# SyncE issues every first load in the order of need, table ids are read from memory into registers, and TensorE multiplies zeros at the start

## The chip, the cores and the metric

The kernel runs on one NeuronCore of one Trainium2 chip. The metric is the device time of one execution in microseconds (us); lower is better. A profiled execution gives the rows that are quoted here; its times count from the first instruction of the span.

## The reference

The input `x` has 8 batches of 256 tokens and 1024 features. Four layers follow one another, each added to its own input. All layers multiply 1024 features by a 1024 x 1024 matrix.

```python
x = x + einsum('bsi,boi->bso', x, L0_weight[id0[b]])                  # layer 0: a matrix of its own for each batch
x = x + einsum('bti,oi->bto', x, W1) + b1 + 2 * (x @ A1[id1[b]]) @ B1[id1[b]]   # layer 1: shared matrix, rank-16 branch
x = x + einsum('bsi,oi->bso', x, W2) + b2 + coeff[b] * (x @ (2 * mask[b] - 1))  # layer 2: shared matrix plus a mask of each batch
x = x + einsum('bsd,od->bso', x, W3) + b3 + (x @ A3[id3[b]].T) @ B3[id3[b]].T   # layer 3: shared matrix, rank-16 branch
```

`id0`, `id1` and `id3` are small integer inputs that pick a table entry for each batch.

## The kernel before

**Tiling.** The batches are worked in 4 pairs. A pair's activations lie transposed in eight tiles of 128 features x 512 columns (256 tokens of each batch). Every fp32 operand is split into a high part (ScalarE copies it to fp32r: `act_hi`, `w_hi`) and a low part (VectorE subtracts the high part: `act_lo`, `w_lo`), and TensorE multiplies three times for one product (lines 556 to 558): hi x hi, hi x lo, lo x hi.

**Units.** A weight unit is 128 output features x 1024 inputs, 512 KB, 4 KB in each partition. Four slots hold units (`raw`, `w_hi`, `w_lo`; `RING = 4`). Layers 0 and 2 have a matrix for each batch: unit u serves batch u % 2, 16 units a layer, 24 matmuls of 256 columns each. Layers 1 and 3 are shared: 8 units, 24 matmuls of 512 columns each. A phase is one layer of each kind, a pair has two phases; a phase begins with `own_first_group` on TensorE. Layer 0's result tile o needs units 2o and 2o + 1, is added up on VectorE by `sum_tile` (lines 405 and 408) and then split again for the next layer.

**Who issues what.** SyncE (SP) runs ahead through one queue in program order. `load_pair` loads the ids of the pair by DMA into `pair_ids` and waits for them, reads two ids into registers (`table_rows`, line 184), issues the 16 units of layer 0 (line 162; unit u + 4 only after VectorE has split unit u: `after_split`), reads two more ids, issues 18 small DMAs for the rank-16 branch (`load_lora`, lines 171 and 174), then the units of layer 1, and so on. Only in the first pair GpSimd (POOL) also loads the 4 MB of `w2` (line 231), one unit whenever a unit from the 13th on has been split. ScalarE issues the first pair's eight `x` tiles, five at once and three after the ids have been seen.

**The start.** ScalarE and VectorE split `x` tiles 0 to 4, unit 0, `x` tiles 5 to 7, then units 1, 2, 3. `w_ready` counts the split units (from an initial 4), `units_done` the units TensorE has finished with, `tile_drained` the result tiles added up; `own_group` waits for `tile_drained` before it writes a bank again.

Of the kernel before, what the change touches and what calls it, by code (L numbers as in the profile page):

```python
# [62 lines left out]

LORA_AFTER = 3

FIRST_AT_ONCE = 5
FIRST_SPLIT = 5


def build(nc, x, ids, coeff, w0, w1, w2, w3, mask, b1, b2, b3, a1, a3, lb1, lb3, out):  # L70
    with ExitStack() as ctx:
        def sb(name, shape, dt):
            return ctx.enter_context(nc.sbuf_tensor(name, shape, dt))

        def sem(name):
            return ctx.enter_context(nc.semaphore(name))
# [21 lines left out]
        pair_ids = sb("pair_ids", [1, 3 * PAIR], I32)  # L98
# [3 lines left out]
        ids_loaded = sem("ids_loaded")  # L102
# [3 lines left out]
        first_loaded = [sem(f"first_loaded{k}") for k in range(KT)]  # L106
        w2_loaded = sem("w2_loaded")
        warm_ready = sem("warm_ready")
        lora_loaded = sem("lora_loaded")
# [20 lines left out]
        ids_seen = sem("ids_seen")  # L130
        pair_entered = sem("pair_entered")
        block = ctx.enter_context(nc.Block())

        def tile(buf, o):
            return buf[:, bass.ds(o * N, N)]

        def slot(buf, s):
            return buf[:, s * UNIT:(s + 1) * UNIT]

        def stacked(b):  # L140

# [7 lines left out]
        @block.sync  # L149
        def _(sp):  # L150
            def after_split(p, u):

                sp.wait_ge(w_ready, PAIR_UNITS * p + u + 1)

            def after_merge(p, u):

                sp.wait_ge(merged_ready, OWN_UNITS * p + u - RING - PHASE_UNITS + 1)

            def load_group(p, g, base, buf, free, src_of):
                for j in range(RING):  # L160
                    free(p, base + RING * g + j)
                    sp.dma_start(slot(buf, j), src_of(j)).then_inc(raw_loaded[j], 16)  # L162

            def pick(table, i):
                return table[bass.ds(i, 1), :, :].rearrange("a p n -> (a p) n")

            def load_lora(p, half, a_ids, a_table, b_table):

                sp.wait_ge(lora_ready, 2 * p + half + 1)
                for b in range(PAIR):  # L170
                    sp.dma_start(lora_a_raw[:, b * KT * RANK:(b + 1) * KT * RANK],  # L171
                                 pick(a_table, a_ids[b])).then_inc(lora_loaded, 16)
                    for g in range(2 * STACK):
                        sp.dma_start(lora_b_raw[g * RANK:(g + 1) * RANK, b * D:(b + 1) * D],  # L174
                                     pick(b_table, a_ids[b])).then_inc(lora_loaded, 16)

            def load_pair(p, last):

                sp.dma_start(pair_ids[:, :], ids[bass.ds(p, 1), :]).then_inc(ids_loaded, 16)
                sp.wait_ge(ids_loaded, 16 * (p + 1))  # L180
                sp.sem_inc(ids_seen, 1)

                def table_rows(kind, entries):
                    return [sp.value_load(pair_ids[0:1, PAIR * kind + b:PAIR * kind + b + 1],  # L184
                                          min_val=0, max_val=entries - 1) for b in range(PAIR)]

                rows = table_rows(0, w0.shape[0] // OT)
                with sp.Fori(0, OWN_GROUPS) as g:
                    load_group(p, g, 0, raw, after_split,
                               lambda j: pick(w0, rows[j % PAIR] * OT + 2 * g + j // 2))  # L190
                load_lora(p, 0, table_rows(1, a1.shape[0]), a1, lb1)
                with sp.Fori(0, OT // RING) as g:
                    load_group(p, g, OWN_UNITS, raw, after_split, lambda j: pick(w1, RING * g + j))

                def mask_unit(g):
                    return lambda j: pick(mask, (PAIR * p + j % 2) * OT + 2 * g + j // 2)

# [13 lines left out]

            with sp.Fori(0, PAIRS - 1) as p:
                load_pair(p, False)
            load_pair(PAIRS - 1, True)
# [28 lines left out]
        def _(act):  # L243
# [24 lines left out]
            def first_hi(k):  # L268

                act.wait_ge(first_loaded[k], 16)  # L270
                nc.scalar.activation(tile(act_hi[0], k), tile(resid, k), ACT.Copy).then_inc(act_hi_ready, 1)

            def next_input_hi(p, k):

# [74 lines left out]
                shared_layer(p, 3, last)  # L349


            for k in range(FIRST_AT_ONCE):
                act.dma_start(tile(resid, k), x[k, :, :]).then_inc(first_loaded[k], 16)

            act.wait_ge(warm_ready, 1)
            nc.scalar.activation(warm[:, 1:2], warm[:, 0:1], ACT.Copy)
            for k in range(FIRST_SPLIT):
                if k == 2:

                    act.wait_ge(ids_seen, 1)  # L360
                    for later in range(FIRST_AT_ONCE, KT):
                        act.dma_start(tile(resid, later), x[later, :, :]).then_inc(first_loaded[later], 16)
                first_hi(k)
            weight_hi(0, 0, 0)
            for k in range(FIRST_SPLIT, KT):
                first_hi(k)
            for u in range(1, RING):
                weight_hi(0, u, u)
            with act.Fori(0, PAIRS - 1) as p:
                pair(p, False)  # L370
            pair(PAIRS - 1, True)
# [3 lines left out]
        def _(dve):  # L375
# [156 lines left out]
            for k in range(FIRST_SPLIT):  # L532
                input_lo(0, k, tile(resid, k))
            weight_lo(0, 0, 0)
            for k in range(FIRST_SPLIT, KT):
                input_lo(0, k, tile(resid, k))
            for u in range(1, RING):
                weight_lo(0, u, u)
            with dve.Fori(0, PAIRS - 1) as p:
                pair(p, False)  # L540
            pair(PAIRS - 1, True)
# [3 lines left out]
        def _(pe):  # L545
# [33 lines left out]
            def own_first_group(f):  # L579
# [15 lines left out]
                unit_split(f, 3)  # L595
                unit(3, range(KT)).then_inc(units_done, 1)

            def low_rank(f):
# [26 lines left out]
            with pe.Fori(0, PHASES) as f:  # L625
                own_first_group(f)
                with pe.Fori(1, OWN_GROUPS) as g:
                    own_group(f, g)

# [6 lines left out]
                for o in range(2, OT):  # L636
# [12 lines left out]
                            low_rank_out(done)  # L649
                    if o >= LORA_AFTER:  # L650
                        low_rank_out(o)


# [42 lines left out]
```

## Time and profile before

| | |
|---|---|
| median of 3 runs | 787.01 us (785.88 to 787.5) |
| span of the profiled execution, first to last instruction | 784.1 us |
| median less span | 2.9 us |
| TensorE busy | 766.3 us, 98% of the span, 4992 matmuls |
| VectorE, ScalarE, GpSimd busy | 536.2, 362.6, 19.7 us |
| bytes moved | 131.24 MB, mean 167 GB/s |

The profile gives for its own execution the span and no other time, so what lies around the span is taken as the 2.9 us between it and the median. A matmul's end is modelled, so a TensorE that is 98% busy isn't one at its peak; the start-to-start distance of the matmuls says how fast they go.

### The profile page before, as it was taken

How to read it: one execution, taken by the hardware profiler on the slowest of the kernel's cores; microseconds unless marked ns; L12 is line 12 of the kernel's file. 1: busy time of each engine (PE TensorE's matmuls, PEld its weight loads, DVE VectorE, ACT ScalarE, POOL GpSimd, SP SyncE). 2: the span in 40 equal slices, each digit the busy share in tenths (PEclk: the TensorE clock that was granted, in tenths of full speed). 3: DMA queues.
4: the chain of work that ended last, by engine and by line, in shares of the span. 5: the costliest groups of instructions: out<-in, count | busy, mean ns of one | idle time of the engine just before them, and what ended most of it. 6: DMA issues, size and time to landing. Idle time of an engine off the chain costs nothing.

```text
span 784.1 us, 14165 instructions
## 1 busy us (share of the span) xinstructions
PE 766.3 (98%) x4992; PEld 704.6 (90%) x4992; DVE 536.2 (68%) x593; ACT 362.6 (46%) x426; POOL 19.7 (3%) x40
## 2 busy tenths in 40 slices
PE   2999999999999999999999999999999999999998
PEld 2998889988999889998899988999889998899886
DVE  5767779854586687975457667897456775799631
ACT  5435457541354455743234445664324444576410
POOL 1011000001000000000100000000010000000000
PEclk9999999999999999999999999999999999999999
DMA  7688534543666443553556634464275563445311
GB/s 256 226 223 324 178 115 160 168 161 106 242 189 219 138 156 107 168 186 121 198 188 188 222 108 160 134 209 149 63 273 168 168 214 99 169 144 184 107 54 54
DMA packets 43028, 131.24 MB, mean 167 GB/s; under 512 B 6664, under 2 KB 8712, under 8 KB 43016
## 3 DMA queue, kind: packets, MB, share of 16 engines
q1 hardware_dynamic: 38664, 118.51, 45.8%
q0 software_dynamic: 3200, 10.50, 3.9%
q10 hardware_dynamic: 1152, 2.10, 0.8%
q14 instruction: 9, 0.07, 0.0%
q8 instruction: 3, 0.05, 0.0%
HBM read 122.70 MB, written 8.39 MB: 167 GB/s over the span
## 4 chain that ended last, share of the span: by engine, by line
PE 94%; DMA 2%; SPq 1%; DVE 1%; issue 1%; ACT 0%; DVEq 0%; ACTq 0%
PE bank L556 29%; PE bank L557 29%; PE bank L558 29%; PE bank L606 4%; DMA raw<-w_dram 2%; PE bank L616 2%; SPq L174 1%; DVE w_lo L377 0%; DMA pair_ids<-ids_dram 0%; ACT w_hi L249 0%; SPq L184 0%; SPq L162 0%; DVE resid L405 0%; DVE resid L408 0%; SPq L171 0%
## 5 line engine op out<-in xcount | busy, mean ns | idle before, releaser
L556 PE MATMUL bank<-act_hi,w_hi 128*128 128x256 f32 (+1 forms) x1536 | 490.7, 319 | 14.6 <-DVE w_lo L377 14.4
L557 PE MATMUL bank<-act_lo,w_hi 128*128 128x256 f32 (+1 forms) x1536 | 490.3, 319 | 0.0
L558 PE MATMUL bank<-act_hi,w_lo 128*128 128x256 f32 (+1 forms) x1536 | 489.7, 319 | 0.0
L556 PEld LDWEIGHTS bank<-act_hi,w_hi 128*128 128x128 f32 x1536 | 293.6, 191 | 33.8 <-DVE w_lo L377 14.4
L558 PEld LDWEIGHTS bank<-act_hi,w_lo 128*128 128x128 f32 x1536 | 293.6, 191 | 20.3
L557 PEld LDWEIGHTS bank<-act_lo,w_hi 128*128 128x128 f32 x1536 | 293.8, 191 | 18.1
L377 DVE TENSOR_TENSOR w_lo<-raw,w_hi 128x1024 fp32r<-128x1024 f32 x128 | 156.0, 1223 | 132.8 <-ACT w_hi L249 132.0
L249 ACT ACTIVATE w_hi<-raw 128x1024 fp32r<-128x1024 f32 x128 | 134.5, 1056 | 221.4 <-PE bank L558 195.3
L265 ACT ACTIVATE act_hi<-resid 128x512 fp32r<-128x512 f32 (+1 forms) x96 | 60.7, 632 | 135.5 <-DVE resid L411 96.1
L411 DVE SCALAR_TENSOR_TENSOR resid<-bank,bias,resid 128x512 f32<-128x512 f32 (+1 forms) x96 | 70.4, 748 | 56.0 <-PE bank L616 48.5
L377 DVE TENSOR_TENSOR act_lo<-resid,act_hi 128x512 fp32r<-128x512 f32 (+1 forms) x104 | 71.1, 686 | 17.7 <-ACT act_hi L265 11.2
L388 DVE SCALAR_TENSOR_TENSOR merged<-raw,coeff_sb,w_sb 128x1024 f32<-128x1024 f32 x64 | 81.2, 1278 | 0.3
L377 DVE TENSOR_TENSOR w_lo<-merged,w_hi 128x1024 fp32r<-128x1024 f32 x64 | 78.0, 1219 | 2.9 <-ACT w_hi L260 2.9
L260 ACT ACTIVATE w_hi<-merged 128x1024 fp32r<-128x1024 f32 x64 | 67.0, 1048 | 13.1 <-PE bank L558 13.1
L253 ACT ACTIVATE raw<-raw 128x1024 f32<-128x1024 int32 x64 | 66.1, 1045 | 0.0
L405 DVE TENSOR_TENSOR resid<-bank,act_hi 128x512 f32 (+1 forms) x32 | 22.0, 689 | 13.8 <-PE bank L558 13.8
L606 PE MATMUL bank<-act_lo,lora_a 128*128 128x256 f32 x128 | 31.1, 283 | 0.0
L606 PE MATMUL bank<-act_hi,lora_a 128*128 128x256 f32 x128 | 31.0, 283 | 0.0
L236 POOL DMA_DIRECT2D out_dram<-resid x24 | 13.0, 540 | 506.5 <-DVE resid L411 502.2
L606 PEld LDWEIGHTS bank<-act_lo,lora_a 128*128 128x128 f32 x128 | 24.5, 192 | 0.3
L606 PEld LDWEIGHTS bank<-act_hi,lora_a 128*128 128x128 f32 x128 | 24.5, 191 | 0.3
L408 DVE TENSOR_TENSOR resid<-resid,act_lo (+1 forms) x32 | 22.2, 692 | 3.3
(21 smaller groups left out, 159.3 us busy)
## 6 DMA issues: line engine op xcount, KB each, us to landing
raw<-w_dram SPq DMA_DIRECT2D x128, 512.0 KB, 4.0
raw<-mask_dram SPq DMA_DIRECT2D x64, 512.0 KB, 3.4
lora_b_raw<-lb_dram SPq DMA_DIRECT2D x128, 64.0 KB, 2.2
merged<-x_dram SPq DMA_DIRECT2D x24, 256.0 KB, 3.2
out_dram<-resid POOLq DMA_DIRECT2D x24, 256.0 KB, 2.4
w_sb<-w_dram POOLq DMA_DIRECT2D x8, 512.0 KB, 6.0
resid<-x_dram ACTq DMA_DIRECT2D x8, 256.0 KB, 5.9
out_dram<-resid SPq DMA_DIRECT2D x8, 256.0 KB, 2.1
```

Of the source, the lines that this page charges most:

```text
L249: nc.scalar.activation(slot(w_hi, s), slot(raw, s), ACT.Copy).then_inc(w_hi_ready, 1)
L253: nc.scalar.activation(slot(raw, s), slot(raw_mask, s), ACT.Copy, scale=2.0, bias=-1.0).then_inc(sign_ready, 1)
L260: nc.scalar.activation(slot(w_hi, s), slot(merged, s), ACT.Copy).then_inc(w_hi_ready, 1)
L265: nc.scalar.activation(tile(act_hi[(layer + 1) % 2], o), tile(resid, o), ACT.Copy).then_inc(act_hi_ready, 1)
L377: return nc.vector.tensor_tensor(dst, src[0], src[1], ALU.subtract)
L388: nc.vector.scalar_tensor_tensor(slot(merged, s), slot(raw, s), coeff_sb[:, bass.ds(PAIR * p + b, 1)], w2_sb[:, bass.ds(o * UNIT, UNIT)], ...
L408: nc.vector.tensor_tensor(tile(resid, o), tile(resid, o), tile(act_lo[0], o).bitcast(F32), ALU.add).then_inc(tile_drained, 1)
L411: nc.vector.scalar_tensor_tensor(tile(resid, o), banks[bank][:, :], bias[:, bass.ds((layer - 1) * OT + o, 1)], tile(resid, o), ALU.add, AL ...
L556: nc.tensor.matmul(out_ap, hi, x_hi, start=(k == 0), stop=False)
L557: nc.tensor.matmul(out_ap, hi, x_lo, start=False, stop=False)
L558: last = nc.tensor.matmul(out_ap, lo, x_hi, start=False, stop=(close and k == KT - 1))
L606: last = nc.tensor.matmul(banks[LORA_BANK][:, cols], a, part[:, k * N + b * TOKENS:k * N + (b + 1) * TOKENS], start=(k == 0 and i == 0), s ...
```

## The change

- SyncE issues all first loads. The first pair's `x` goes as eight DMAs instead of eight, but each now covers two feature tiles and one batch (128 partitions x 2 rows of 1 KB): batch 0's four, then unit 0 in two halves, unit 2 (batch 0), batch 1's four, then units 1 and 3 (batch 1).
- `pair_ids` and its DMA and wait are gone for all pairs. `table_rows` now reads the ids straight from their tensor in device memory.
- ScalarE and VectorE split by batch in the same order. All four first units and all input tiles are announced to the steady loops at once, when the last is split (`dve.sem_inc(w_ready, RING)`).
- TensorE first multiplies zeros, 14 matmuls of 512 columns into the bank of the rank-16 branch, and then works the first four units in the order 0, 2, 1, 3 in a copy of the group made for the purpose; the rest of the first phase is a second copy of the loop's body.

```diff
-            def load_pair(p, last):
-
-                sp.dma_start(pair_ids[:, :], ids[bass.ds(p, 1), :]).then_inc(ids_loaded, 16)
-                sp.wait_ge(ids_loaded, 16 * (p + 1))
-                sp.sem_inc(ids_seen, 1)
+            def first_input(b):
+                for j in range(FIRST):
+                    sp.dma_start(two_tiles(resid, j, b), x[2 * j:2 * j + 2, :, b * TOKENS:(b + 1) * TOKENS].rearrange(
+                        "k p n -> p k n")).then_inc(first_loaded[b][j], 16)
+
+            def load_pair(p, first, last):
 
                 def table_rows(kind, entries):
-                    return [sp.value_load(pair_ids[0:1, PAIR * kind + b:PAIR * kind + b + 1],
+                    return [sp.value_load(ids[bass.ds(p, 1), PAIR * kind + b:PAIR * kind + b + 1],
                                           min_val=0, max_val=entries - 1) for b in range(PAIR)]
 
+                if first:
+                    first_input(0)
                 rows = table_rows(0, w0.shape[0] // OT)
-                with sp.Fori(0, OWN_GROUPS) as g:
+                if first:
+
+                    half = UNIT // 2
+                    for h, loaded in enumerate((first_weights_loaded, raw_loaded[0])):
+                        sp.dma_start(raw[:, h * half:(h + 1) * half],
+                                     pick(w0, rows[0] * OT)[:, h * half:(h + 1) * half]).then_inc(loaded, 16)
+                    sp.dma_start(slot(raw, 2), pick(w0, rows[0] * OT + 1)).then_inc(raw_loaded[2], 16)
+                    first_input(1)
+                    for j in (1, 3):
+                        sp.dma_start(slot(raw, j), pick(w0, rows[1] * OT + j // 2)).then_inc(raw_loaded[j], 16)
+                with sp.Fori(1 if first else 0, OWN_GROUPS) as g:
...
             nc.vector.memset(warm[:, 0:1], 0.0).then_inc(warm_ready, 1)
+            nc.vector.memset(lora_h[:, :].bitcast(F32), 0.0).then_inc(warm_ready, 1)
...
+            for j in range(FIRST):
+                first_lo(j, 0)
+            for h in range(2):
+                dve.wait_ge(first_weights_hi, h + 1)
+                cols = slice(h * UNIT // 2, (h + 1) * UNIT // 2)
+                minus_hi(w_lo[:, cols], (raw[:, cols], w_hi[:, cols].bitcast(F32))).then_inc(first_weights_ready, 1)
+            for n, s in enumerate((2, 1, 3)):
+                if n == 1:
+                    for j in range(FIRST):
+                        first_lo(j, 1)
+                dve.wait_ge(first_weights_hi, 3 + n)
+                minus_hi(slot(w_lo, s), (slot(raw, s), slot(w_hi, s).bitcast(F32))).then_inc(first_weights_ready, 1)
+            dve.wait_ge(first_weights_ready, 5)
+            dve.wait_ge(first_ready, PAIR * FIRST)
+            dve.sem_inc(w_ready, RING)
+            dve.sem_inc(act_ready, KT)
...
+            def first_group():
+
+                for s in (0, 2, 1, 3):
+                    cols = batch_cols[s % PAIR]
+                    bank = banks[s // PAIR][:, cols]
+                    if s:
+                        pe.wait_ge(first_weights_ready, {2: 3, 1: 4, 3: 5}[s])
+                    for k in range(KT):
+                        if s == 0 and k % (KT // 2) == 0:
+                            pe.wait_ge(first_weights_ready, k // (KT // 2) + 1)
+                        if s < 2 and k % 2 == 0:
+                            pe.wait_ge(first_ready, FIRST * s + k // 2 + 1)
+                        last = products(s, bank, cols, 0, range(k, k + 1))
...
+            pe.wait_ge(warm_ready, 2)
+            for i in range(WARM_MATMULS):
+                nc.tensor.matmul(banks[LORA_BANK][:, :], lora_h[:, 0:P], lora_h[:, :], start=True, stop=True)
```

**SyncE's queue at the start of the program, before.** `pair_ids` is the small table of the pair's ids on the chip, `raw` a weight slot.

```order
L179 DMA pair_ids<-ids_dram 1x6
L180 ISA
L184 TENSOR_LOAD pair_ids
L184 ISA x2
L184 TENSOR_LOAD pair_ids
L184 ISA x2
L188 UNCONDITIONAL_BRANCH
L188 ISA
L162 ISA
L162 DMA raw<-w_dram 128x1024
```

**The same place now.** `resid` receives the input; `ids_dram_ptr` is the address of the ids' tensor.

```order
L183 DMA resid<-x_dram 128x2x256 x4
L189 TENSOR_LOAD ids_dram_ptr
L189 TENSOR_LOAD ids_dram
L189 ISA x2
L189 TENSOR_LOAD ids_dram_ptr
L189 REGISTER_ALU
L189 TENSOR_LOAD ids_dram
L189 ISA x2
L199 ISA
L199 DMA raw<-w_dram 128x512
L199 ISA
L199 DMA raw<-w_dram 128x512
```

Four input DMAs stand ahead of the first weights, and two loads to a register that read the chip's own table have become four, two of an address and two of an id.

**SyncE's queue between the units of layer 0 and those of layer 1, before.**

```order
L184 TENSOR_LOAD pair_ids
L184 ISA x2
L184 TENSOR_LOAD pair_ids
L184 ISA x2
L169 ISA
L171 ISA
L171 DMA lora_a_raw<-a_dram 128x128
L174 DMA lora_b_raw<-lb_dram 16x1024 x8
```

**The same place now.**

```order
L189 TENSOR_LOAD ids_dram_ptr
L189 REGISTER_ALU
L189 TENSOR_LOAD ids_dram
L189 ISA x2
L189 TENSOR_LOAD ids_dram_ptr
L189 REGISTER_ALU
L189 TENSOR_LOAD ids_dram
L189 ISA x2
L175 ISA
L175 DMA lora_a_raw<-a_dram 128x128
L178 DMA lora_b_raw<-lb_dram 16x1024 x8
```

Here too four loads stand where two stood, ahead of the rank-16 DMAs and of layer 1's units; the same holds in the middle of each pair, and at the head of each pair, where the DMA of the ids is gone.

**VectorE's first instructions now** (`act_lo` and `w_lo` are the low parts of input and weights).

```order
L550 MEMSET warm 128x1
L551 MEMSET lora_h 128x512
L399 TENSOR_TENSOR act_lo<-resid,act_hi 128x2x256 x4
L399 TENSOR_TENSOR w_lo<-raw,w_hi 128x512 x2
L399 TENSOR_TENSOR w_lo<-raw,w_hi 128x1024
L399 TENSOR_TENSOR act_lo<-resid,act_hi 128x2x256 x4
L399 TENSOR_TENSOR w_lo<-raw,w_hi 128x1024 x2
```

Before, five whole tiles stood ahead of unit 0, three behind it and then three units. Now the last split of the start is that of unit 3, and `w_ready` moves only behind it.

## Rows read from the trace of the kernel before

**Rows 1.** The page: span, busy time, the chain that ended last

```profile
PE 766.3 (98%) x4992; PEld 704.6 (90%) x4992; DVE 536.2 (68%) x593; ACT 362.6 (46%) x426; POOL 19.7 (3%) x40
...
PE 94%; DMA 2%; SPq 1%; DVE 1%; issue 1%; ACT 0%; DVEq 0%; ACTq 0%
```

**Rows 2.** Who waited for whom on TensorE, whole span (us in total, times, longest)

```profile
PE bank L556 <- DVE act_lo L377: 0.2, 1, 0.2
```

**Rows 3.** The chain that ended last, 0 to 40 us (start us, us, what)

```profile
5.49 6.49 DMA raw<-w_dram
12.00 1.06 ACT w_hi L249
13.09 1.24 DVE w_lo L377
```

**Rows 4.** The start in stretches: busy us of each engine, clock, DMA share, GB/s

```profile
2.00:4.00 2.00, 0.00 (x0) 0.00 (x0) 0.00 (x0) 0.75 (x1) 1.76 (x4) 1.00 0.80 261
4.00:6.00 2.00, 0.00 (x0) 0.00 (x0) 0.71 (x2) 1.77 (x4) 0.00 (x0) 1.00 0.70 87
6.00:8.00 2.00, 0.00 (x0) 0.00 (x0) 0.59 (x1) 0.36 (x1) 0.00 (x0) 1.00 0.86 309
...
12.00:14.00 2.00, 0.00 (x0) 0.00 (x0) 0.91 (x1) 2.00 (x3) 0.00 (x0) 1.00 1.04 414
14.37:18.17 3.80, 3.80 (x18) 3.80 (x18) 3.80 (x5) 3.09 (x4) 0.00 (x0) 1.00 0.61 210
18.17:27.50 9.33, 9.33 (x79) 9.33 (x79) 6.25 (x8) 3.70 (x4) 0.00 (x0) 1.00 0.69 227
```

**Rows 5.** Splits of the first input (lines 271, 377): ns min/median/max

```profile
L271 ACT ACTIVATE act_hi<-resid x8: 612/614/631, 4.6 to 14.0; 128x512 fp32r<-128x512 f32 x8
L377 DVE TENSOR_TENSOR act_lo<-resid,act_hi x8: 684/688/693, 5.3 to 15.4; 128x512 fp32r<-128x512 f32 x8
```

**Rows 6.** Weight loads of line 162, whole span

```profile
L162 SPq DMA_DIRECT2D raw<-w_dram x128: 327/333/455, 5.5 to 735.1; - x128
...
DMA to landing us min/median/max: 3.1/3.5/9.3
```

**Rows 7.** Register loads of line 184, whole span; SyncE's wait for the ids

```profile
L184 SPq TENSOR_LOAD <-pair_ids x24: 261/273/617, 3.6 to 704.9; - x24
...
SPq L181 <- DMA pair_ids<-ids_dram: 6.6, 4, 2.0
```

**Rows 8.** SyncE, ScalarE, VectorE, TensorE around layer 1, first pair

```profile
53.55 2.37 SPq L162 DMA_DIRECT2D raw<-w_dram  x4
...
59.87 1.06 ACT L249 ACTIVATE w_hi<-raw 128x1024 fp32r<-128x1024 f32 x1 [6.55 <-DMA raw<-w_dram]
...
62.12 0.28 PE L558 MATMUL bank<-act_hi,w_lo 128*128 128x256 f32 x1
62.32 0.49 PE L556 MATMUL bank<-act_hi,w_hi 128*128 128x512 f32 x1
```

**Rows 9.** The chain that ended last, 54 to 71 us

```profile
54.92 8.68 DMA raw<-w_dram
...
70.30 0.50 PE bank L556
```

**Rows 10.** The same place in the second pair: ScalarE

```profile
242.56 1.06 ACT L249 ACTIVATE w_hi<-raw 128x1024 fp32r<-128x1024 f32 x1 [1.82 <-PE bank L558]
...
248.38 1.06 ACT L249 ACTIVATE w_hi<-raw 128x1024 fp32r<-128x1024 f32 x1 [3.40 <-PE bank L558]
```

**Rows 11.** Head of the second pair: SyncE

```profile
188.28 0.29 SPq L179 DMA_DIRECT2D pair_ids<-ids_dram  x1
192.20 2.40 SPq L162 DMA_DIRECT2D raw<-w_dram  x4
```

**Rows 12.** TensorE's clock at the end of the span, by stretches

```profile
780.85:782.70 1.85, 0.00 (x0) 0.00 (x0) 0.75 (x1) 0.00 (x0) 0.00 (x0) 1.00 0.11 41
782.80:784.10 1.30, 0.00 (x0) 0.00 (x0) 0.00 (x0) 0.00 (x0) 0.00 (x0) 0.52 0.31 117
```

More of the change, by code:

```diff
@@ L64 @@
 LORA_AFTER = 3
-FIRST_AT_ONCE = 5
-FIRST_SPLIT = 5
+FIRST = KT // 2
+WARM_MATMULS = 14
 def build(nc, x, ids, coeff, w0, w1, w2, w3, mask, b1, b2, b3, a1, a3, lb1, lb3, out):
@@ L105, in build @@
         stage_loaded = [sem(f"stage_loaded{s}") for s in range(STAGE)]
-        first_loaded = [sem(f"first_loaded{k}") for k in range(KT)]
+        first_loaded = [[sem(f"first_loaded{b}_{j}") for j in range(FIRST)] for b in range(PAIR)]
+        first_weights_loaded = sem("first_weights_loaded")
+        first_weights_hi = sem("first_weights_hi")
+        first_weights_ready = sem("first_weights_ready")
+        first_hi_ready = sem("first_hi_ready")
+        first_ready = sem("first_ready")
         w2_loaded = sem("w2_loaded")
@@ L127, in build @@
         results_stored = sem("results_stored")
-        ids_seen = sem("ids_seen")
         pair_entered = sem("pair_entered")
@@ L138, in slot, with two_tiles @@
             return buf[:, s * UNIT:(s + 1) * UNIT]
+        def two_tiles(buf, j, b):
+            return buf[:, j * 2 * N:(j + 1) * 2 * N].rearrange("p (k b n) -> p k b n", k=2, b=PAIR)[:, :, b, :]
         def stacked(b):
@@ L210, in load_pair @@
                             stage_loaded[k % STAGE], 16)
-            with sp.Fori(0, PAIRS - 1) as p:
-                load_pair(p, False)
-            load_pair(PAIRS - 1, True)
+            load_pair(0, True, False)
+            with sp.Fori(1, PAIRS - 1) as p:
+                load_pair(p, False, False)
+            load_pair(PAIRS - 1, False, True)
             for o in range(OT):
@@ L266, in result_hi, with first_hi, first_weights_half @@
                                      ACT.Copy).then_inc(act_hi_ready, 1)
-            def first_hi(k):
-                act.wait_ge(first_loaded[k], 16)
-                nc.scalar.activation(tile(act_hi[0], k), tile(resid, k), ACT.Copy).then_inc(act_hi_ready, 1)
+            def first_hi(j, b):
+                act.wait_ge(first_loaded[b][j], 16)
+                nc.scalar.activation(two_tiles(act_hi[0], j, b), two_tiles(resid, j, b), ACT.Copy).then_inc(
+                    first_hi_ready, 1)
+            def first_weights_half(h):
+                act.wait_ge((first_weights_loaded, raw_loaded[0])[h], 16)
+                cols = slice(h * UNIT // 2, (h + 1) * UNIT // 2)
+                nc.scalar.activation(w_hi[:, cols], raw[:, cols], ACT.Copy).then_inc(first_weights_hi, 1)
             def next_input_hi(p, k):
@@ L349, in pair @@
                 shared_layer(p, 3, last)
-            for k in range(FIRST_AT_ONCE):
-                act.dma_start(tile(resid, k), x[k, :, :]).then_inc(first_loaded[k], 16)
             act.wait_ge(warm_ready, 1)
             nc.scalar.activation(warm[:, 1:2], warm[:, 0:1], ACT.Copy)
[L357 to L368, printed above, removed]
+            for j in range(FIRST):
+                first_hi(j, 0)
+            for h in range(2):
+                first_weights_half(h)
+            act.wait_ge(raw_loaded[2], 16)
+            nc.scalar.activation(slot(w_hi, 2), slot(raw, 2), ACT.Copy).then_inc(first_weights_hi, 1)
+            for j in range(FIRST):
+                first_hi(j, 1)
+            for s in (1, 3):
+                act.wait_ge(raw_loaded[s], 16)
+                nc.scalar.activation(slot(w_hi, s), slot(raw, s), ACT.Copy).then_inc(first_weights_hi, 1)
+            act.sem_inc(w_hi_ready, RING)
+            act.sem_inc(act_hi_ready, KT)
             with act.Fori(0, PAIRS - 1) as p:
@@ L531, in _, with first_lo @@
             dve.sem_inc(lora_ready, 1)
[L532 to L538, printed above, removed]
+            def first_lo(j, b):
+                dve.wait_ge(first_hi_ready, FIRST * b + j + 1)
+                minus_hi(two_tiles(act_lo[0], j, b),
+                         (two_tiles(resid, j, b), two_tiles(act_hi[0], j, b).bitcast(F32))).then_inc(first_ready, 1)
+            for j in range(FIRST):
+                first_lo(j, 0)
+            for h in range(2):
+                dve.wait_ge(first_weights_hi, h + 1)
+                cols = slice(h * UNIT // 2, (h + 1) * UNIT // 2)
+                minus_hi(w_lo[:, cols], (raw[:, cols], w_hi[:, cols].bitcast(F32))).then_inc(first_weights_ready, 1)
+            for n, s in enumerate((2, 1, 3)):
+                if n == 1:
+                    for j in range(FIRST):
+                        first_lo(j, 1)
[5 more added lines that the diff above has]
+            dve.sem_inc(act_ready, KT)
             with dve.Fori(0, PAIRS - 1) as p:
@@ L596, in own_first_group @@
                 unit(3, range(KT)).then_inc(units_done, 1)
+            def first_group():
[10 more added lines that the diff above has]
+                        last = products(s, bank, cols, 0, range(k, k + 1))
+                        if s == 3 and k == 0:
+                            last.then_inc(units_done, 1)
+                    if s != 2:
+                        last.then_inc(units_done, 1)
             def low_rank(f):
@@ L624, in _, with phase_rest @@
             pe.sem_inc(units_done, RING)
-            with pe.Fori(0, PHASES) as f:
-                own_first_group(f)
+            pe.wait_ge(warm_ready, 2)
+            for i in range(WARM_MATMULS):
+                nc.tensor.matmul(banks[LORA_BANK][:, :], lora_h[:, 0:P], lora_h[:, :], start=True, stop=True)
+            def phase_rest(f):
                 with pe.Fori(1, OWN_GROUPS) as g:
@@ L651, in _ @@
                         low_rank_out(o)
+            first_group()
+            phase_rest(0)
+            with pe.Fori(1, PHASES) as f:
+                own_first_group(f)
+                phase_rest(f)
 def kernel(x, itok_B_3_7, itok_B_0_23, condB_coeff, itok_B_6_15, mask_Bx4096x4096_ik1, L0_cond_weight,
```

2 lines of the change are left out of this document (removed).

## The prediction, made blind

> **What bounds the kernel now.** The page comes first: TensorE is busy 98% of the span and holds 94% of the chain that ended last [rows 1]. The list of waits then shows how little it waits once it runs: past the start there is one wait, of 0.2 us [rows 2]. So the time is the moment at which TensorE starts, plus 4992 matmuls at their own pace, plus the tail, and a change pays only where it moves the start or makes a wait. The chain of the start says what TensorE waited for: the first weight unit is issued at 5.49, lands 6.49 us later, is split in 1.06 and 1.24 us [rows 3], and the first matmul begins at 14.37 [rows 4]. The stretches add two things. From 14.37 to 18.17 there are 18 matmuls, 0.211 us each (256 columns at 1.2 GHz); from 18.17 to 27.50 there are 79, 0.118 us each, near what 2.4 GHz makes of it [rows 4]. The clock column reads 1.00 in both, so at the start the pace is to be believed, not the column. Starting slow costs 3.80 - 18 x 0.118 = 1.7 us. And the DMA engines move 261 GB/s from 2 to 4, only 87 from 4 to 6, then 309, then about 410 [rows 4].
>
> Then the place where the one wait stands. In the first pair layer 1's first unit is issued at 53.55, behind two register loads and 18 small DMAs of the rank-16 branch. It reaches ScalarE at 59.87, after 6.55 us without work there; TensorE's last matmul of layer 0 starts at 62.12 and the next at 62.32 [rows 8]. A little later the chain goes through a weight load of 8.68 us and ends in TensorE's wait at 70.30 [rows 9]. This place has no slack in the first pair: what SyncE loses before it, TensorE loses, unless the DMA engines give it back.
>
> **The change, part by part.** *The unknown* is t, the time of one register load from device memory; the trace has none. The nearest row below is the same instruction reading the chip's own table, 0.27 us median [rows 7]. Above, the small DMA that fetched the ids from the same tensor held SyncE for up to 2.0 us, 6.6 / 4 = 1.65 in the mean [rows 7]. It has descriptors and a write to confirm, which a register load has not, so t is nearer the lower row: I take 0.6 us, twice it and a bit, and keep 0.27 and 2.0. The address loads count the same, so two ids cost 4t.
>
> *When the first weights land.* SyncE's first issue stays near 1.0 us. Four input DMAs at about 0.45 us with the gap between them (0.33 to 0.46 each [rows 6]) end at 2.9. Register work between load and issue takes about 1.0. The first half unit is issued at 3.9 + 4t. A whole unit lands 3.1 us after its issue on idle engines [rows 6]; 0.52 MB at 410 GB/s are 1.3 of that, half of it 0.65, so the half lands 2.5 us after its issue: at 6.4 + 4t = 8.8. The bytes set another floor: batch 0's 1.05 MB and the half's 0.26 MB. By the stretches 0.7 MB have moved by 6.0 and 1.05 by 7.1 [rows 4]; with 0.65 for the half and 0.6 from last byte to landing, plus 0.15 for pieces of 1 KB, this floor is 8.5. So 8.8 it is, as against 11.98 now.
>
> *What TensorE does with it.* Half a unit is split in 0.6 and 0.7 us, as an input tile of the same 512 columns was [rows 5], so real work starts near 10.2, 4.1 us earlier. But it can't keep that. From the landing of the first half another 0.26 + 0.52 MB of weights at 410 GB/s (1.9 us), batch 1's 1.05 MB (3.0 at about 350), and 1.05 MB of weights (2.6) must come, so the last unit lands 7.5 us later, at 16.3. Its splits end at 18.7 (1.06 + 1.23 + handoffs). Only then does `w_ready` move, and SyncE may refill slot 0: before, the refill followed the split of unit 0 alone, at 14.3. The refill lands 3.2 later at 21.9, is split by 24.2, and VectorE adds up result tile 0 behind it (two instructions of 0.69) by 25.7. TensorE's second group, which writes the same bank, begins there. Four units of 24 matmuls take 11.5 us, so TensorE would be through at 21.7 had it never waited; it waits about 1.3 us for unit 1 and 2.6 us for the second group. Before, the second group began at 18.17 + 78 x 0.118 = 27.4, without a wait. **The start gains 27.4 - 25.7 = 1.7 us**, 1.95 at most by the floor of the bytes.
>
> *The zeros* need only VectorE's memset, and run from about 1.6 to 7.5 at the slow pace (14 x 0.43). They take TensorE time that nothing else wants. They save at most the 1.7 us of the slow start, but TensorE waits for splits twice behind it, and either pace reaches those waits in time (at the slow pace the first two units end some 1.7 us later, against a wait of 1.3). I book them at 0 to 0.4, taken as 0; without those waits they would be worth 1.7.
>
> *Layer 1 of the first pair.* SyncE reads 2 ids with 4t where it needed 2 x 0.27: it is later by X = 4t - 0.5 = 1.9 us. The lower bound of what TensorE loses is 0: the load that landed 6.3 us after its issue did so beside `w2` and rank-16 traffic, the median is 3.5 [rows 6, 8], and the gap lets `w2` get ahead. The upper bound is all of X. I take half, **0.9 us lost**.
>
> *The same place in pairs 2 to 4.* ScalarE's takes of new units step by 2.88 us from 242.56, so the next could have been at 245.4; it was at 248.38, and TensorE did not wait [rows 2, 10]. In the first pair the same lateness was 6.1 and just fitted [rows 8]. So some 3 us are free there, more than X up to t = 0.88. Cost 0. *Heads of pairs*: from the ids' DMA to the first issue 3.9 us pass now [rows 11], 4t + 1.0 after, less up to t = 0.73. Cost 0, covered by the ring of four units. *The second copy of the phase* adds instructions to fetch, not to execute; 0 to 0.3, taken as 0. *The tail* is untouched.
>
> **Sum.** 784.1 - 1.7 + 0.9 = 783.3 of span, with the 2.9 us around it 786.2; **786.2 us**, 0.1% under the median of 787.01. With 0.2% (1.6 us) as about what a measurement of this kernel can tell from no change, that is no change.
>
> The Trainium skill's page "DMA: Bandwidth & Descriptors", section "Latency and other measured facts", puts the floor of such a load at about 600 ns; by it the sum would be as above, and anything over the floor would make it worse. No row here shows it.
>
> **The rivals.**
>
> *Slow register loads: slower.* The place is SyncE's queue, twice in the first pair. Everything hangs on t: the start gives 4.05 - 4t, layer 1 takes (4t - 0.5) / 2, so the change turns at t = 0.72 us. At t = 1.0 the start gives 0 and layer 1 takes 1.75 to 3.5; pairs 2 to 4 exceed their 3 us by 0.5 each, 1.5 in all: 787.0 + 1.8 + 1.5 = 790.3. At the upper row, 2.0, it would be about +25 us. For it speaks that from 4 to 6 us, when the first loads run, the memory traffic crawls [rows 4]; against it, that the same instruction on the chip's own memory takes 0.27. Chance 0.25. The Trainium skill ("Runtime: NRT & Kernel Launch", section "The ~15µs preamble/postamble breakdown") speaks of some 1.3 us for such loads at launch, one round trip to device memory; by that it would be about 796. No row here shows it.
>
> *Cheap loads or a hidden delay: faster.* With t near 0.4, or with the delay before layer 1 wholly swallowed by lighter DMA traffic, the start's 1.95 stays: 785.1. For it speaks the 3.5 us median landing against the 6.3 of that place. Chance 0.27.
>
> *The clock falls in the new wait.* TensorE waits some 2.6 us before its second group. At the end of the span the granted clock was down to 0.52 by 782.8, 1.9 us after the last matmul [rows 12]. If it falls here, the second group starts at 1.2 GHz and costs 1.7 us: 787.9. For it speaks that row, against it that 96 matmuls stand directly ahead. The Trainium skill ("TensorE: Matmul & The Clock Gate", "HAM oscillation") has idle gaps bring the slow clock back, which is this rival. Chance 0.13.
>
> *The change does not do what it says*: TensorE's first real matmul is early by 4 us and none of it is undone, since the refill comes in time: 783 us. The counting of `w_ready` speaks against it. Chance 0.03, within the faster ones.
>
> **How the numbers follow.** The forecast, between 785.4 and 787.2, has 0.32. Faster by over 0.2% (under 785.4) are the cheap-load case and the last one: 0.30. Slower by over 0.2% (over 788.6) are slow loads and a part of the clock case on top of a lossy layer 1: 0.28. The rest, 0.42, is within. The range goes from 784.8, the full start gain with a little more, to 790.3, the slow loads of 1.0 us; slower loads still are left out with about 0.1, and as much below.
>
> **What the profile after would show.** Right: four register loads of about 0.6 us in a row; the first split half near 9 us; real matmuls from about 10.2, waits of TensorE of 1 to 3 us before the third unit it works and before the second group, the latter behind VectorE's lines of the first sum; at layer 1 of the first pair a wait of about 1 us, and none there in later pairs. Wrong: loads over 0.8 us, waits for `w_lo` at layer 1 in every pair, a slow pace behind the second wait, or a second group that begins well before 25.

## The result, and the profile after

The changed kernel takes 794.71 us (median of 4 runs, 794.36 to 795.86), the kernel before 786.69 us in the same comparison: ratio 1.0102, 95% interval 1.0088 to 1.0117. It is 8.0 us slower, outside the forecast range of 784.8 to 790.3. The profiled spans are 793.0 and 784.1 us, 8.9 apart. A run of the changed kernel takes 1.7 us more than its span (794.69 and 793.0); by the same 1.7 us the profiled execution of before took some 785.8 us (an estimate), near its fastest run of 785.88. So the rows put the loss up to 0.9 us higher than the medians do, and the 2.9 us that the forecast had around the span are in part this.

On the page of the changed kernel the busy shares are those of [rows 1], but the chain is not.

```profile
span 793.0 us, 14162 instructions
...
PE 80%; SPq 7%; DVE 4%; DMA 4%; issue 3%; ACT 2%; DVEq 0%; ACTq 0%
PE bank L593 25%; PE bank L594 25%; PE bank L595 25%; PE bank L662 4%; DMA raw<-w_dram 4%; SPq L178 3%; SPq L189 3%; PE bank L672 2%; DVE w_lo L399 2%; ACT w_hi L267 1%; DVE resid L427 1%; DVE resid L430 1%; SPq L183 0%; SPq L175 0%; SPq L166 0%
```

TensorE's share of the chain fell from 94% to 80%, and SyncE's queue rose to 7%, 3% of it in the new register loads of line 189. TensorE's waits, which were one of 0.2 us past the start [rows 2], are now these (us in total, times, longest):

```profile
PE bank L593 <- DVE w_lo L399: 8.3, 3, 4.0
PE bank L593 <- DVE resid L430: 3.2, 1, 3.2
...
PE bank L593 <- DVE act_lo L399: 0.7, 3, 0.3
```

The three waits for `w_lo` are the first split weights (4.0, after the zeros), unit 1 (0.9) and layer 1 in the first pair (3.3). Of those for `act_lo`, one is that of [rows 2], a little longer; the other two stand at layer 1 of pairs 2 and 3. The wait of 3.2 for a sum of line 430 is that of the second group.

To see where the time goes, the starts of the n-th real matmul are compared between two traces (zeros left out; 4992 matmuls, 24 to a unit, counted from 0). Each cell is how much later than before that matmul starts, in us of the span:

| n-th real matmul | 0 | 48 | 96 | 120 | 360 | 384 | 432 | 1152 | 1680 | last |
|---|---|---|---|---|---|---|---|---|---|---|
| place | first | unit 1 | second group | | | layer 1 | | layer 3 | layer 1, pair 2 | |
| changed kernel | -3.2 | -1.5 | 1.9 | 3.5 | 3.5 | 6.9 | 7.0 | 7.0 | 7.9 | 8.9 |
| direct_only | 0.2 | 0.7 | 0.7 | 0.7 | 0.7 | 4.2 | 5.3 | 5.3 | 6.0 | 7.4 |
| loads_early | -2.5 | -1.3 | 2.1 | 4.5 | 4.9 | 4.8 | 4.2 | 4.2 | 4.2 | 4.2 |
| release | -3.2 | -1.9 | -1.8 | -1.8 | -1.8 | 4.1 | 5.3 | 5.3 | 6.0 | 7.0 |
| ids_table | -3.7 | -3.8 | 0.4 | 1.8 | 1.8 | 3.2 | 3.2 | 3.2 | 3.2 | 3.2 |
| table_release | -4.1 | -4.0 | -3.9 | -3.9 | -3.9 | -4.0 | -4.6 | -4.6 | -4.6 | -4.6 |

The row of the changed kernel has four losses: 3.5 at the second group, 1.6 right behind it, 3.4 at layer 1 of the first pair, and 1.9 at layer 1 of pairs 2 to 4.

**The register loads.** Line 189 over the whole span (ns min/median/max of one):

```profile
L189 SPq TENSOR_LOAD <-ids_dram_ptr x24: 830/1116/1720, 2.9 to 715.8; - x24
L189 SPq TENSOR_LOAD <-ids_dram x24: 458/466/702, 4.3 to 716.7; - x24
```

The id takes 0.47 us against 0.27 from the chip's own table [rows 7]. The address ahead of it takes 1.12. So an id costs 1.59 us by the medians, 0.8 a load, where I had 0.6. The median hides a spread that depends on the place: of the four loads in a row, those at the start took 3.2 us together and those ahead of layer 1 in the first pair 4.0 (addresses of 1.71 and 1.31).

**The start**, as the chain that ended last goes through it (start us, us, what):

```profile
0.88 0.43 SPq L183
...
2.90 1.40 SPq L189
4.32 0.52 SPq L189
...
7.05 0.38 SPq L199
...
10.72 7.27 DMA raw<-w_dram
18.01 1.07 ACT w_hi L388
19.10 1.23 DVE w_lo L399
20.32 1.24 DVE w_lo L399
...
21.89 3.67 DMA raw<-w_dram
25.73 1.07 ACT w_hi L267
...
27.97 0.69 DVE resid L427
28.79 0.70 DVE resid L430
...
29.62 0.38 PE bank L593
```

This is the chain that the forecast named, in its order: loads, weights, splits of the last unit, refill, its split, the sum of tile 0, second group. The refill is issued at 21.89 where it was issued at 14.57 before; the second group starts at 29.62 and not at 27.68.

**The clock**, by stretches (columns as in [rows 4]: busy us and count of TensorE, weight loads, VectorE, ScalarE, GpSimd; clock, DMA share, GB/s):

```profile
9.60:11.10 1.50, 0.00 (x0) 0.00 (x0) 0.65 (x1) 1.15 (x2) 0.00 (x0) 0.50 0.62 157
11.20:16.30 5.10, 5.10 (x24) 5.10 (x25) 2.31 (x3) 2.52 (x5) 0.00 (x0) 0.50 1.02 349
25.90:29.31 3.41, 0.48 (x5) 0.28 (x3) 2.35 (x3) 1.95 (x2) 0.00 (x0) 1.00 0.96 347
29.62:33.10 3.48, 3.48 (x17) 3.48 (x18) 3.00 (x4) 2.74 (x3) 0.00 (x0) 0.55 0.82 227
```

The 14 matmuls of zeros ended at 7.2. Four idle microseconds later the first 24 real matmuls run at the pace of 1.2 GHz (5.10 us for 24, 0.21 each): the zeros bought nothing. The same happens at the second group: TensorE does almost nothing for 3.2 us, and the next 17 matmuls run at the slow clock. That is the 1.6 us between the cells of 96 and 120.

**Layer 1 in the first pair**, SyncE in order of time. The kernel before, beside [rows 8]:

```profile
42.35 0.33 SPq L162
...
44.26 0.33 SPq L171
```

The changed kernel:

```profile
45.85 0.33 SPq L166 DMA_DIRECT2D raw<-w_dram  x1
51.39 0.34 SPq L175 DMA_DIRECT2D lora_a_raw<-a_dram  x1
...
60.64 1.69 SPq L166 DMA_DIRECT2D raw<-w_dram  x3
```

and what TensorE and ScalarE make of it:

```profile
66.86 1.06 ACT L267 ACTIVATE w_hi<-raw 128x1024 fp32r<-128x1024 f32 x1 [10.03 <-DMA raw<-w_dram]
...
69.23 0.50 PE L593 MATMUL bank<-act_hi,w_hi 128*128 128x512 f32 x1 [3.32 <-DVE w_lo L399]
```

From the end of the last unit's issue (46.18) to the first rank-16 DMA 5.2 us pass, where it was 1.6 before (42.68 to 44.26). ScalarE takes layer 1's first unit 6.2 us after its issue, as before (6.3), so the 3.6 us come through to TensorE nearly whole: a wait of 3.3.

### The profile page after: what moved, and what is told of

The parts are those of the page before. It is cut to its first block, busy times and chain, and to the rows that moved or that the text cites. A ratio compares the mean times of both kernels' runs of the same rounds, so it can differ in the third digit from the quotient of the medians.

```text
span 793.0 us, 14162 instructions
## 1 busy us (share of the span) xinstructions
PE 775.7 (98%) x5006; PEld 710.6 (90%) x5006; DVE 536.6 (68%) x595; ACT 362.9 (46%) x427; POOL 19.7 (2%) x40
## 4 chain that ended last, share of the span: by engine, by line
PE 80%; SPq 7%; DVE 4%; DMA 4%; issue 3%; ACT 2%; DVEq 0%; ACTq 0%
PE bank L593 25%; PE bank L594 25%; PE bank L595 25%; PE bank L662 4%; DMA raw<-w_dram 4%; SPq L178 3%; SPq L189 3%; PE bank L672 2%; DVE w_lo L399 2%; ACT w_hi L267 1%; DVE resid L427 1%; DVE resid L430 1%; SPq L183 0%; SPq L175 0%; SPq L166 0%
## 5 line engine op out<-in xcount | busy, mean ns | idle before, releaser
L399 DVE TENSOR_TENSOR w_lo<-raw,w_hi 128x1024 fp32r<-128x1024 f32 (+1 forms) x129 | 156.1, 1215 | 145.6 <-ACT w_hi L267 139.2
L267 ACT ACTIVATE w_hi<-raw 128x1024 fp32r<-128x1024 f32 x124 | 130.1, 1056 | 224.7 <-PE bank L595 155.6
```

Source lines behind the costliest of these rows:

```text
L267: nc.scalar.activation(slot(w_hi, s), slot(raw, s), ACT.Copy).then_inc(w_hi_ready, 1)
L399: return nc.vector.tensor_tensor(dst, src[0], src[1], ALU.subtract)
```

## The experiments

All times are medians of the runs beside runs of the kernel before on the same chip; a ratio is given with its 95% interval. The matmul table above holds a row for five of the kernels.

**direct_only.** The kernel before with the loads alone.

```diff
-                sp.dma_start(pair_ids[:, :], ids[bass.ds(p, 1), :]).then_inc(ids_loaded, 16)
-                sp.wait_ge(ids_loaded, 16 * (p + 1))
                 sp.sem_inc(ids_seen, 1)
...
-                    return [sp.value_load(pair_ids[0:1, PAIR * kind + b:PAIR * kind + b + 1],
+                    return [sp.value_load(ids[bass.ds(p, 1), PAIR * kind + b:PAIR * kind + b + 1],
```

> The kernel before with one part of the change alone: the ids are read from device memory into registers, and the ids' DMA and its wait are gone. Theory (register loads in SyncE's queue): an id costs about 1.6 to 2.0 us (1.12 or more for the address, 0.47 for the id) where it cost 0.27. At the start the DMA's wait is saved and the loads cost as much: the first weights are issued at 5 to 6 us as before, start within 0.5 us of before. At layer 1 of the first pair SyncE is 3.5 us later and TensorE with it (a wait of 3 us or more there), pairs 2 to 4 lose 0.4 to 0.7 each: about 5.3 us in all, 792.0 us. Rival (the loss at layer 1 comes from the new order of the start or from the second copy of the phase): no loss there, 786.7 us.

Measured: 792.76 us, ratio 1.0074 (1.0057 to 1.0091). TensorE past the start, and the clock in the wait and behind it:

```profile
PE bank L554 <- DVE w_lo L375: 3.4, 1, 3.4
```

```profile
63.60:67.30 3.70, 0.81 (x4) 0.69 (x5) 2.13 (x3) 1.06 (x1) 0.53 (x1) 1.00 0.83 331
67.40:70.70 3.30, 3.30 (x10) 2.56 (x9) 2.35 (x4) 2.52 (x3) 0.00 (x0) 0.50 0.88 323
```

With nothing of the new start in it, the loss at layer 1 is there, 3.5 us, and that of pairs 2 to 4. The rival that put it down to the new start or the second copy of the phase falls. Here the clock fell in the wait at layer 1, which in the changed kernel's trace it did not. One thing was expected otherwise: the first weights are issued at 7.29 and not between 5 and 6, as one address load at the start took 2.36 us, though TensorE starts only 0.2 us later. The loads alone are three quarters of the change's loss (6.1 of 8.0 us).

**loads_early.** The changed kernel with the same loads in another place of SyncE's queue.

```diff
-                with sp.Fori(1 if first else 0, OWN_GROUPS) as g:
+                else:
+                    load_group(p, 0, 0, raw, after_split, lambda j: pick(w0, rows[j % PAIR] * OT + j // 2))
+                lora_rows = table_rows(1, a1.shape[0])
+                with sp.Fori(1, OWN_GROUPS) as g:
...
-                load_lora(p, 0, table_rows(1, a1.shape[0]), a1, lb1)
+                load_lora(p, 0, lora_rows, a1, lb1)
```

> The changed kernel, but the two ids of layer 1 are read from device memory behind the first four units of layer 0, where SyncE has nothing to do but wait, and not ahead of the rank-16 DMAs. Same number of loads, same instructions. Theory (it is SyncE's lateness ahead of layer 1): the 3.4 us in the first pair and 1.9 us in the others are gone, the start keeps its loss of 3.7: 789.4 us. Rival (memory traffic or instruction fetch makes layer 1's units late): stays at 794.7 us.

Measured: 789.08 us, ratio 1.0028 (1.0016 to 1.0040), on the mark. In its row of the table nothing is lost at layer 1 in any pair. So it isn't that ids are read from memory, but that SyncE does it at the one place where TensorE has no slack behind it. Its start was somewhat worse in the profiled execution: the first address load took 2.13 us, and behind the wait for the second group 28 matmuls ran at the slow clock. The longest address load of all traces is here too, 4.93 us, but at the head of the second pair (at 198 us), where it cost nothing.

```profile
L189 SPq TENSOR_LOAD <-ids_dram_ptr x24: 833/1012/4927, 2.9 to 711.2; - x24
```

**ids_table.** The changed kernel with the ids' DMA and table of before (the DMA issued ahead of the first input).

```diff
+                sp.dma_start(pair_ids[:, :], ids[bass.ds(p, 1), :]).then_inc(ids_loaded, 16)
                 if first:
                     first_input(0)
+                sp.wait_ge(ids_loaded, 16 * (p + 1))
+                sp.sem_inc(ids_seen, 1)
...
-                    return [sp.value_load(ids[bass.ds(p, 1), PAIR * kind + b:PAIR * kind + b + 1],
+                    return [sp.value_load(pair_ids[0:1, PAIR * kind + b:PAIR * kind + b + 1],
```

> The changed kernel with the ids fetched as before, by a DMA into a table on the chip (issued ahead of the first input), everything else as changed. Theory: layer 1 loses nothing in any pair (5.3 us back), and the first weights are issued near 5 instead of 7.05, so the second group starts about 1 us earlier but still behind the late refill and at the slow clock: span 6 us under the changed kernel's 793.0, about 788.5 us of time. Rival (loads are not what costs): 794.7 us.

Measured: 788.36 us, ratio 1.0022 (1.0001 to 1.0042), with runs from 785.7 to 792.32. The first weights are issued at 4.90, and the wait for the second group is still there:

```profile
PE bank L599 <- DVE w_lo L405: 4.3, 2, 3.0
PE bank L599 <- DVE resid L436: 3.9, 1, 3.9
```

At layer 1 of the first pair it lost 1.4 us that I had not expected: its first unit was taken 7.7 us after its issue there and not 6.3. Why that transfer was slower is not shown; with no slack at this place it goes into the time.

**zeros_gap.** The changed kernel with 12 more matmuls of zeros in the wait before the second group.

```diff
             first_group()
+            for i in range(GAP_MATMULS):
+                nc.tensor.matmul(banks[LORA_BANK][:, :], lora_h[:, 0:P], lora_h[:, :], start=True, stop=True)
             phase_rest(0)
```

> The changed kernel with 12 more matmuls of zeros (2.6 us at the fast pace) between the first group and the second, in the 3.2 us in which TensorE waits there. Theory (the wait lets the clock fall): the second group runs at 0.12 us a matmul from its first one, 1.6 us less than the changed kernel, 793.1 us. Rival (the slow pace has another cause, as a phase of the clock's own): the slow stretch stays, 794.7 us, or up to 0.5 more if the zeros outlast the wait.

Measured: 794.17 us, ratio 1.0101 (1.0083 to 1.0120): by time alone, no difference from the changed kernel, and above the 793.1 expected. The trace shows why:

```profile
31.00:33.00 2.00, 2.00 (x19) 2.00 (x19) 1.94 (x3) 1.04 (x2) 0.00 (x0) 1.00 0.75 205
65.00:69.00 4.00, 0.84 (x2) 0.75 (x3) 2.09 (x3) 1.06 (x1) 0.53 (x1) 0.83 0.85 336
69.00:71.00 2.00, 2.00 (x6) 1.52 (x6) 1.12 (x2) 1.54 (x3) 0.00 (x0) 0.50 0.86 313
```

The slow stretch of the second group is gone (19 matmuls in 2.0 us), as expected. But now the clock falls in the wait at layer 1. The four traces that have TensorE idle before the second group (changed kernel, loads_early, ids_table, no_zeros) all have the slow stretch behind it. Here, with the stretch filled, it is gone, and so it is in the traces where the wait itself is gone. So the fall in an idle stretch is shown for this place. A kernel with two such waits pays at one or at both: no_zeros, below, paid at both.

**no_zeros.** The changed kernel with `WARM_MATMULS = 0`.

> The changed kernel without the 14 matmuls of zeros, nothing else. Theory (the zeros are worth nothing here: TensorE stands idle for 4 us behind them and the clock falls again, and the waits for unit 1 and for the second group absorb either pace): within 0.5 us of the changed kernel's 794.7. Rival (they save the slow start): 1.7 us more, 796.4 us.

Measured: 795.76 us, ratio 1.0101 (1.0084 to 1.0118), as the changed kernel's 1.0102. The median is 1.1 us above the changed kernel's, outside the 0.5 expected, but the kernel before took 787.10 beside it. By the ratios the zeros change nothing, but the two intervals together leave room for 1.8 us, so the rival's 1.7 us is not excluded here; w2_no_zeros, below, is the closer comparison. The profiled execution, at 795.2 us of span, had the slow clock behind both waits.

**release.** The changed kernel with slots released as they are split.

```diff
                 minus_hi(w_lo[:, cols], (raw[:, cols], w_hi[:, cols].bitcast(F32))).then_inc(first_weights_ready, 1)
+            dve.wait_ge(first_weights_ready, 2)
+            dve.sem_inc(w_ready, 1)
...
+                if s == 1:
+                    dve.wait_ge(first_weights_ready, 4)
+                    dve.sem_inc(w_ready, 2)
             dve.wait_ge(first_weights_ready, 5)
             dve.wait_ge(first_ready, PAIR * FIRST)
-            dve.sem_inc(w_ready, RING)
+            dve.sem_inc(w_ready, 1)
```

> The changed kernel, but slots are released for refill as each first unit is split (slot 0 after unit 0, slots 1 and 2 after unit 1, slot 3 after unit 3) and not all four after the last. Theory: the refill lands behind unit 3, near 20 us, the second group starts without a wait, so the start is 1 to 1.5 us ahead of before in place of 3.7 behind; the loads at layer 1 still cost 3.4 to 5 us in the first pair and 1.9 in the others: 790 us, 792 if the clock falls in the wait at layer 1. Rival (the late release is not the cause of the second group's wait): 794.7 us.

Measured: 790.57 us, ratio 1.0046 (1.0030 to 1.0062). In its row of the table TensorE is 1.8 us ahead of before from the second group on, where the changed kernel is 3.5 behind: the late release alone is worth 5.3 us there, its wait and the slow clock behind it. Over the whole kernel 4.1 us of it are left in the medians, since layer 1 of the first pair takes more back, 5.9 us and 1.2 for the clock: the loads are still there, and the first unit was taken 8.0 us after its issue and not 6.2.

**table_release.** Both repairs together, ids_table and release.

> The changed kernel with both repairs: ids by DMA through the table on the chip, and slots released as they are split. Theory: TensorE goes on 3.6 us ahead of before from the first unit on, and loses 0 to 1.5 us of it at layer 1 of the first pair, where the weights come as late as before against a TensorE that is not stopped: 783 to 784.5 us, 0.3% to 0.45% faster than before. Rival (the new order of the start is itself the worse one): 786.6 us or more.

Measured: 783.08 us, ratio 0.9948 (0.9931 to 0.9965): faster than before. All waits of TensorE (the first line is the start behind the zeros, 2.4, and one wait of 0.2; the other is the zeros' own):

```profile
PE bank L604 <- DVE w_lo L405: 2.6, 2, 2.4
PE bank L695 <- DVE lora_h L557: 1.6, 1, 1.6
```

The new order of the first loads, which the rival held to be the worse one, is worth about 4 us once neither the loads nor the release stand against it.

**table_release_w2, and w2_again.** As table_release, with `w2` out of the way of layer 1.

```diff
-                pool.wait_ge(w_ready, OWN_UNITS + o + 1)
+                pool.wait_ge(w_ready, OWN_UNITS + o + 1 - 2 * RING)
```

> As table_release, and GpSimd loads w2 eight units earlier (from the 5th split on, 25 to 50 us, not from the 13th), out of the way of layer 1's first units. Theory (layer 1 of the first pair is late because the DMA engines carry w2 beside rank-16 rows and units): the first unit lands 3 to 4 us after its issue, no wait of TensorE there: 0.2 to 1.5 us under table_release, about 783.0 us. Rival (SyncE's queue alone makes it late): no difference from table_release.

> table_release_w2 once more, on the same chip as the two kernels with other counts of zeros, as their reference: 781.5 us, 0.9927 of before within 0.2%.

Measured: 781.54 us, ratio 0.9927 (0.9910 to 0.9943), and 0.9943 (0.9927 to 0.9958) the second time. The first unit of layer 1 is now taken 3.8 us after its issue (50.69 to 54.46 in the trace), where it was 5.6 in table_release's trace and 6.3 before. But the intervals overlap with table_release's, and no wait stood there in its trace either, so that this edit gains is not shown. It gives the place slack, no more.

**w2_no_zeros and bridge.** table_release_w2 with 0 and with 28 matmuls of zeros.

> table_release_w2 without zeros. There TensorE waits for nothing behind its start, so a slow start is no longer absorbed, but its clock was slow at the start in spite of 14 zeros, since it stood idle for 3 us behind them. Theory (14 zeros are too few to matter): within 0.7 us of table_release_w2's 781.5, both ways. Rival (they shorten the slow stretch): 1 to 1.7 us more, 783 us.

> table_release_w2 with 28 matmuls of zeros, enough to reach from 1.6 us to the first split weights near 10.5 (some 10 at 0.43 us, 18 at 0.22). Theory (the clock falls in the idle time behind the zeros): real matmuls run at 0.12 us from the first, 1.7 us less than with 14, 779.8 us; less is left where the splits then become what TensorE waits for. Rival (the waits for the splits of units 2 and 1 take it back): 781.5 us.

Measured beside w2_again (0.9943, 781.91 us): w2_no_zeros 0.9938 (0.9923 to 0.9953), 781.59 us; bridge 0.9943 (0.9926 to 0.9959), 781.74 us. The trace of bridge:

```profile
2.00:5.70 3.70, 3.70 (x10) 2.83 (x10) 0.69 (x1) 0.99 (x3) 1.76 (x4) 1.00 0.80 212
5.80:10.50 4.70, 4.36 (x20) 3.26 (x18) 2.79 (x5) 3.16 (x5) 0.00 (x0) 1.00 0.96 285
10.50:16.00 5.50, 5.26 (x41) 5.06 (x42) 4.02 (x6) 3.66 (x6) 0.00 (x0) 1.00 1.04 376
```

The clock is up from 5.8 us on and stays up, and real matmul 24 begins 5.2 us before that of the kernel before, against 3.8 to 4.3 in the traces with 14 zeros or none. At matmul 48 it is 3.8, against 3.1 to 4.0 in the others: TensorE has waited 1.1 us for the splits of unit 1. The expectation missed and its rival held: what the fast clock gains is given back to the wait for the data within 48 matmuls.

## Why the prediction was wrong

**What failed is more than one term**, and all of them erred to the same side. In us of the span:

| term | forecast | traces |
|---|---|---|
| start, up to the second group | -1.7 | +1.9 |
| slow clock behind that wait | 0 | +1.6 |
| layer 1, first pair | +0.9 | +3.4 |
| layer 1, pairs 2 to 4 | 0 | +1.9 |
| sum | -0.8 | +8.8 (spans: 8.9) |

**The size of t**, "twice it and a bit", 0.6 us, is the step that runs through the table. The address load, which I had counted "the same" as the id's, takes 1.12 us, over twice as long as the id's 0.47. The loads' mean of 0.8 lies past the forecast's own turning point of 0.72 and so turned its sign, into the slow-loads rival, to which I gave 0.25. The floor of 0.6 us for one load that stood beside the choice is undercut by the ids, 0.46 at least. But t alone does not give the result. With the loads as they were measured at each place (3.2 us for four at the start, 4.0 at layer 1, 3.5 to 3.7 in the later pairs) the forecast's own sum is 787.0 - 0.8 + 1.8 + 0.4 = 788.4, still 6.3 us under the measured time. The rest is in the size of the start's chain, in the half at layer 1 and in the clock, below.

The Trainium skill ("Runtime: NRT & Kernel Launch", section "The ~15µs preamble/postamble breakdown") has some 1.3 us for loads from device memory at launch. The address load's 1.12 us agrees with it roughly, the value's 0.47 does not; the estimate of 796 us that the prediction worked out by it is 1.3 above the measured time. That it comes so near is luck: it takes all four loads at 1.3 us, more than they took, and leaves out the slower start and the clock.

**The start**, forecast as a gain of 1.7 to a second group at 25.7, is a loss of 1.9 to one at 29.6. The chain was the right one, its size was not, and this is the largest miss. Of the 3.9 us between the two starts, 0.9 are the loads and the flight behind them (the first weights issued at 7.05, not 6.3, the first half unit split from 9.79, not 8.9). Some 2 are the DMA engines: from 8 to 12 us they move 220 to 269 GB/s, where I had booked 350 to 410 in one piece, so the last unit is taken at 19.23 and not near 16.3. The loads come behind a gap (51 GB/s from 6 to 8), and the DMA engines are not full behind it, 0.79 and 0.73 where the full queues of [rows 4] have 1.04:

```profile
8.00:10.00 2.00, 0.00 (x0) 0.00 (x0) 0.55 (x1) 0.21 (x1) 0.00 (x0) 0.87 0.79 269
10.00:12.00 2.00, 0.80 (x3) 0.81 (x4) 1.39 (x2) 1.05 (x2) 0.00 (x0) 0.50 0.73 220
```

How much the input's smaller pieces of 1 KB add is not tested. The rest is the refill, issued 0.3 us behind the last split and 3.8 us to its use in place of 3.2.

**The clock** was a rival with 0.13. It fell, and cost 1.6 where I had 1.7. The mechanism was named and the price was right, but the sum had it at nothing; the wait was also longer than forecast, 3.2 us and not 2.6.

**Layer 1 of the first pair**: mechanism and place were right, the loss was 3.4 and not 0.9. X at this place was 3.6 (two address loads of 1.31 and 1.71 us, 502 ns for an id in the mean), and the half that I let the DMA engines give back was not given back: the unit was taken 6.2 us after its issue, as before. The term should have been X.

**Pairs 2 to 4**: that only "some 3 us are free" fits. SyncE is 3.3 to 3.5 us later there, and 0.9, 0.6 and 0.4 us are lost, 1.9 in all. I had booked 0 at t = 0.6. The loads there took 0.87 to 0.93 us in the mean, at the turn of 0.88, for which the sum gives 0.4 us in all; the gaps between the loads add to X, and the traces do not split up the rest.

**Heads of pairs and the middles of pairs** cost nothing, as booked. **The zeros** are worth nothing, as booked, but for another reason than the one I gave first: 14 of them don't reach the first data, and the clock is down again by then; bridge shows that even where they reach, the splits take it back. "Without those waits they would be worth 1.7" stays open: the wait for the second group is gone in w2_no_zeros, w2_again and bridge, but bridge, the only one with a fast start, still waits 1.1 us for unit 1, and all three take the same time.

## What to carry to other kernels

Before a wait or a DMA is replaced by a direct register load, count the loads that are really issued (an address and a value), and ask what is queued behind them: the same instructions cost 5 us ahead of a place without slack and nothing behind the first four units, twelve units earlier in the queue. A semaphore that is raised once for a whole group holds back the refills behind it; raised one by one it kept 5.3 us at the start here, of which 4.1 reached the time in release. To start earlier pays only as far as the following loads keep up, and a wait of 3 us can cost half as much again in clock. Terms that were each taken at their kinder end (half of X, nothing for the clock, the full rate of the DMA engines) made up more of the miss here than the one unknown price.

## What the runs showed of the hardware that I had not expected

- A register load of an address from device memory took 0.83 to 1.72 us (median 1.12) in the changed kernel, and up to 2.36 in direct_only and 4.93 in loads_early; one of the value behind it 0.46 to 0.70 in the changed kernel, against 0.27 from the chip's own memory.
- Matmuls of nothing but zeros were enough to raise the clock: in bridge they start 0.43 us apart up to 5.64 us and 0.23 us apart from 5.91 on, 4.6 us before any real matmul. The pace shows it; the clock column reads 1.00 from 2 us on.
- The length of a wait alone does not say whether the clock falls. At layer 1 it fell with waits of 3.4 us (direct_only) and 3.8 us (zeros_gap), and not with 3.3 us in the changed kernel; before the second group it fell with 2.8 us (no_zeros) and with 3.2 us (changed kernel).
